# Vision tower on eight cores: the key-key and key-query products of a chunk made as one product of 256 columns

## The chip, the cores and the metric

The kernel runs on all 8 cores of one Trainium2 chip, two cores to an image, four images. The metric is the device time in microseconds (us) of the slowest core, the median of several executions. The engines are named as the profile names them: PE is the matrix engine (PEld its weight loads), DVE the vector engine, ACT the scalar engine, POOL the general-purpose engine, SP the engine that issues most transfers. All data are float32.

## What is computed

An image of 224 by 224 pixels is cut into 4 by 4 patches and embedded into 3137 tokens of 128 features. Then comes a gated delta attention over the tokens of one image, and a feed-forward part whose weights are mixed from eight experts. The part that matters here is the attention's core (`a`, `b` are per-token gates, `St` the 128 by 128 state):

```python
q = _l2norm(_silu(q_c))
k = _l2norm(_silu(k_c))
...
def step(St, inp):
    qt, kt, vt, at, bt = inp
    Sk = jnp.einsum('bij,bj->bi', St, kt)
    a = at[:, None, None]
    b = bt[:, None, None]
    Sn = a * (St - b * Sk[:, :, None] * kt[:, None, :]) + b * vt[:, :, None] * kt[:, None, :]
    ot = jnp.einsum('bij,bj->bi', Sn, qt)
    return (Sn, ot)
```

## The kernel before, in words

The 3137 tokens are 25 chunks of `C` = 128 tokens, the last one of 65. Both cores of an image run the embedding and the whole attention over all 25 chunks; the feed-forward part is split between them, 13 chunks to a core, in 8 units (`UNITS`).

The attention handles two chunks (`G` = 2) in a step, so there are 13 steps, the last with one chunk. Inside a chunk the recurrence over tokens is replaced by matrix work. The products K K^T and K Q^T of the chunk, scaled by decays, give the matrices `Bm` and `Pm`. The triangular system of `Bm` is inverted in six levels (`level_blocks` and `level_update`, lines 1618 to 1671), levels 1 to 4 of them in many products of 32 by 32. The inverse, the state and `Pm` then give the chunk's outputs and the next state (`keys_by_state`, `queries_by_state`, `solve`, `state_change`, `output_change`).

Seven stages of different steps are in flight together. In each turn every engine works through a list of small functions, written out by hand for it in `opening`, `steady`, `closing` and `last`; each function handles one stage of one step and waits on semaphores for what it needs. So each engine runs its instructions strictly in that written order. The names `e, f, i, jj, c, h, m` are the steps in the seven stages of the turn.

Around the change the data go as follows. One bank of PSUM serves a step: `kv_bank(s)`, bank 3 (bank 7 for step 1). PE puts there the products for keys and values (`keys_values`, lines 1713 and 1714, 256 columns each), ACT takes them to `kvg`; then PE puts the transposed keys into the bank's first half (`kt_turn`, line 1978) and the transposed queries into its second half (`q_turn`, lines 1770 and 1771). ACT reads both halves into the arrays `qT` (line 637, with SiLU) and `kT` (line 644), each with the two chunks of a step side by side. `kk_turn` (lines 1839 and 1840) then waits for `kT` and makes four products of 128 columns, two to a chunk: keys by keys into the bank's first half, keys by queries into its second. The stationary operand of both is the chunk's `kT`, loaded for each. DVE multiplies the halves by the decays: `b_turn` (line 1235) makes `Bm`, `p_turn` (line 1243) makes `Pm`. Other readers of `kT` and `qT` are `keys_by_state` (line 1679), `queries_by_state` (line 1687) and `qrows_turn` (line 1863, the queries turned back to rows).

In the profile each float32 product stands as two MATMUL and two LDWEIGHTS records, so 25 chunks give 50 records of line 1839, and in a timeline "x2" is one product.

Of the kernel before, what the change touches and what calls it, by code (L numbers as in the profile page):

```python
# [19 lines left out]
ALU = mybir.AluOpType  # L20
# [9 lines left out]
D = 128  # L30
C = 128
CHUNKS = -(-TOK // C)
LAST = TOK - C * (CHUNKS - 1)
G = 2
# [44 lines left out]
def need(engine, semaphore, value):  # L79

    if value > 0:
        engine.wait_ge(semaphore, value)


def chunks(s):

    return min(G, CHUNKS - G * s)


def on(s):  # L90
    return 0 <= s < STEPS
# [6 lines left out]
def vit_tower(nc, x, pick, embed, projections, biases, taps_kvq, norm_w, WoT, bo, gfc1_wT, gfc1_b, gfc2_wT, gfc2_b,  # L98
              W1, b1, W2, b2, ln_g, ln_b, tv_W1, tv_b1, tv_W2, tv_b2, tv_ln_g, tv_ln_b, out):
    ctx = ExitStack()  # L100
    with ctx:
        def sb(name, shape):
            return ctx.enter_context(nc.sbuf_tensor(name, shape, F32))

        def sbs(count, name, shape):
            return [sb(f"{name}{i}", shape) for i in range(count)]
# [55 lines left out]

        xs = sbs(2, "xs", [D, XS])
        kvg = sbs(5, "kvg", [D, G, 3 * D])
        kT = sbs(4, "kT", [D, G, C])
        qT = sbs(4, "qT", [D, G, C])
        decay = sb("decay", [D, G, C])
        cdecay = sb("cdecay", [D, G, C])
        Bm = sbs(3, "Bm", [D, G, C])
        Pm = sbs(4, "Pm", [D, G, C])  # L170
# [90 lines left out]
        def split(t, n, w):  # L261
            return t[:, 0:n * w].rearrange("p (b c) -> p b c", b=n)
# [13 lines left out]
        def kv_bank(s):  # L276
            return bank[7] if s < EARLY and s % 2 else bank[3]
# [12 lines left out]
            return s - 1 if 0 < s < EARLY else s  # L290

        alpha_bank = graw_bank = gate_bank
        kk_bank, kq_bank = kT_bank, q_bank
        st_bank = bank[5]
        out_bank = bank[6]

# [14 lines left out]
        def at(b, w=C):  # L311
            return slice(b * w, (b + 1) * w)
# [77 lines left out]
        def unit_slots(u):  # L390
            return range(UNIT_STARTS[u], UNIT_STARTS[u + 1])

        def rows(u):
            return LAST if u == UNITS - 1 else D
# [4 lines left out]
        def flat(t):  # L399
            return t.rearrange("p a c -> p (a c)")  # L400
# [545 lines left out]
        def _(dve):  # L946
# [8 lines left out]
            for t in xs:  # L955
                ins = nc.vector.memset(t[:, :], 0.0)
# [3 lines left out]
            for t in xs:  # L960
                ins = nc.vector.memset(t[64:128, HIST:XS], 1.0)
# [267 lines left out]
            def b_turn(e, f, i, jj, c, h, m):  # L1229
                if on(f):  # L1230
                    n = chunks(f)
                    dve.wait_ge(kk_ps, f + 1)
                    dve.wait_ge(cdecay_ready, f + 1)
                    need(dve, high_ps, 3 * (f - 2))
                    nc.vector.tensor_tensor(Bm[f % 3][:, 0:n, :], split(kk_bank(f), n, C), cdecay[:, 0:n, :], ALU.mult).then_inc(B_ready, 1)

            def p_turn(e, f, i, jj, c, h, m):
                if on(f):
                    n = chunks(f)
                    dve.wait_ge(kk_ps, f + 1)  # L1240
                    dve.wait_ge(cdecay_ready, f + 1)
                    need(dve, pz_ps, (f - 3) * G)
                    nc.vector.tensor_tensor(Pm[f % 4][:, 0:n, :], split(kq_bank(f), n, C), cdecay[:, 0:n, :], ALU.mult).then_inc(P_ready, 1)

            def stats2_turn(e, f, i, jj, c, h, m):
                if on(h):
# [143 lines left out]
            def opening(*stages):  # L1390
# [15 lines left out]
                new_blocks_3_turn(*stages)  # L1406
                gsl_turn(*stages)
                b_turn(*stages)
                pairs_turn(*stages)
                xinit_turn(*stages)  # L1410
# [4 lines left out]
                expo1_turn(*stages)  # L1415
                yinit_turn(*stages)
                p_turn(*stages)
                ab_turn(*stages)
                new_blocks_1_turn(*stages)
# [3 lines left out]
            def steady(*stages):  # L1423
# [19 lines left out]
                h1_turn(*stages)  # L1443
                gsl_turn(*stages)
                b_turn(*stages)
                p_turn(*stages)
                stats2_turn(*stages)
                pairs_turn(*stages)
# [17 lines left out]
            def closing(*stages):  # L1466
# [15 lines left out]
                new_blocks_5_turn(*stages)  # L1482
                h1_turn(*stages)
                b_turn(*stages)
                stats2_turn(*stages)
                pairs_turn(*stages)
# [10 lines left out]
                grow_3_turn(*stages)  # L1497
                keys_corrected_first_turn(*stages)
                p_turn(*stages)

            def last(*stages):
# [64 lines left out]
            for u in range(UNITS):  # L1566
                n, p = len(unit_slots(u)), rows(u)
# [7 lines left out]
                for t in range(n):  # L1575
                    ins = nc.vector.bn_stats(fst[0:p, t, :], res[u % 2][0:p, t, :])
# [4 lines left out]
                for t in range(n):  # L1581
                    ins = nc.vector.bn_aggr(fmv[u % 2][0:p, t, :], fst[0:p, t, :])
# [7 lines left out]
        def _(pe):  # L1590
            mm = nc.tensor.matmul
# [243 lines left out]
            def kk_turn(e, f, i, jj, c, h, m):  # L1835
                if on(i):
                    pe.wait_ge(kT_ready, i + 1)
                    for b in range(chunks(i)):
                        mm(kk_bank(i)[:, at(b)], kT[i % 4][:, b, :], kT[i % 4][:, b, :], start=True, stop=True)
                        ins = mm(kq_bank(i)[:, at(b)], kT[i % 4][:, b, :], qT[i % 4][:, b, :], start=True, stop=True)  # L1840
                    ins.then_inc(kk_ps, 1)

            def solve_second_turn(e, f, i, jj, c, h, m):
# [294 lines left out]
            for e in range(NE):  # L2138
                pe.wait_ge(ident_g_ready, e + 1)
                ins = mm(half1, ident_g[:, e, :], flat(tv1[:, e, HALF_FB:FB, :]), start=False, stop=(e == NE - 1))  # L2140
# [106 lines left out]
```

## Time and profile before

| what | value |
|---|---|
| median of 3 runs | 221.44 us (220.43 to 221.79) |
| profiled execution, whole time | 220.19 us |
| span of its slowest core, first to last instruction | 218.4 us (core 3 of 8; the others 215.1 to 217.9) |
| mean granted clock of PE on that core | 0.993 |
| busy share of the span | PE 95%, PEld 83%, DVE 82%, ACT 62%, POOL 43% |

The span is shorter than the whole time by 1.8 us, which lies before the first and after the last instruction. A busy share of PE says little alone, since products are pipelined and their ends are modelled: a product of 128 columns is recorded as lasting longer than the distance to the next one. How fast products follow one another is therefore read from the starts in the timeline, and whether PE waited is read from the idle column.

### The profile page before, as it was taken

How to read it: one execution, taken by the hardware profiler on the slowest of the kernel's cores; microseconds unless marked ns; L12 is line 12 of the kernel's file. 1: busy time of each engine (PE TensorE's matmuls, PEld its weight loads, DVE VectorE, ACT ScalarE, POOL GpSimd, SP SyncE). 2: the span in 40 equal slices, each digit the busy share in tenths (PEclk: the TensorE clock that was granted, in tenths of full speed). 3: DMA queues.
4: the chain of work that ended last, by engine and by line, in shares of the span. 5: the costliest groups of instructions: out<-in, count | busy, mean ns of one | idle time of the engine just before them, and what ended most of it. 6: DMA issues, size and time to landing. Idle time of an engine off the chain costs nothing.

```text
span 218.4 us, 9559 instructions; the slowest of 8 cores (215.1 to 218.4 us)
## 1 busy us (share of the span) xinstructions
PE 206.4 (95%) x3343; PEld 180.4 (83%) x3343; DVE 179.9 (82%) x842; ACT 136.4 (62%) x579; POOL 94.0 (43%) x255
## 2 busy tenths in 40 slices
PE   8988898999999999999999999999999998999990
PEld 7567687889998989899998999998887876889990
DVE  6476778687989899898989899899997856997795
ACT  2036474758588777778687777878567544593050
POOL 3715436343554626354554726364634522201232
PEclk9999999999999999999999999999999999999997
DMA  4466798200000000000000000000000000000111
GB/s 97 97 144 178 227 269 147 12 3 3 5 2 6 0 5 3 5 6 3 3 3 3 3 5 3 5 3 6 3 3 2 5 0 3 0 0 2 51 48 54
DMA packets 13900, 7.72 MB, mean 35 GB/s; under 512 B 5442, under 2 KB 12471, under 8 KB 13854
## 3 DMA queue, kind: packets, MB, share of 16 engines
q1 hardware_dynamic: 13456, 6.68, 12.5%
q10 hardware_dynamic: 398, 0.44, 1.0%
q8 instruction: 27, 0.44, 0.9%
q14 instruction: 19, 0.16, 0.3%
HBM read 6.30 MB, written 0.82 MB: 33 GB/s over the span
## 4 chain that ended last, share of the span: by engine, by line
PE 81%; issue 9%; POOL 5%; DVE 3%; ACT 1%; POOLq 0%; DVEq 0%; ACTq 0%
PE bank L1666 5%; PE bank L1643 4%; PE bank L1713 4%; PE bank L1714 4%; PE bank L2152 3%; PE bank L1699 3%; PE bank L1679 3%; PE bank L1693 3%; PE bank L1687 3%; PE bank L1874 3%; PE bank L1961 3%; PE bank L1762 3%; PE bank L1648 3%; PE bank L1705 3%; PE bank L1998 2%
## 5 line engine op out<-in xcount | busy, mean ns | idle before, releaser
L770 POOL TENSOR_TENSOR oscale<-ovar,half_neg 128x2 f32<-128x2 f32 (+1 forms) x13 | 9.0, 691 | 30.8 <-DVE ovar L1059 30.7
L1666 PE MATMUL bank<-Xd,newblk 32*32 32x32 f32 x800 | 16.7, 195 | 1.0 <-DVE newblk L1042 0.6
L1643 PE MATMUL bank<-Yd,Bm 32*32 32x32 f32 x800 | 16.6, 194 | 0.6 <-DVE Yd L1330 0.6
L1666 PEld LDWEIGHTS bank<-Xd,newblk 32*32 32x32 f32 x800 | 11.2, 106 | 5.8 <-DVE newblk L1042 1.2
L822 POOL TENSOR_TENSOR expo<-euler,logit 128x4 f32<-128x4 f32 x13 | 13.2, 1016 | 5.6 <-ACT logit L524 5.6
L1713 PE MATMUL bank<-SA,xs 128*128 128x256 f32 x50 | 15.4, 390 | 0.0
L943 POOL TENSOR_TENSOR frs<-fve,half_neg 128x2 f32<-128x2 f32 (+2 forms) x8 | 5.2, 649 | 23.6 <-DVE fve L1585 23.6
L1643 PEld LDWEIGHTS bank<-Yd,Bm 32*32 32x32 f32 x800 | 11.5, 105 | 4.6 <-DVE Yd L1330 1.0
L1714 PE MATMUL bank<-SB,xs 128*128 128x256 f32 x50 | 15.0, 382 | 0.0
L866 POOL COPY Y<-Yd 32x64 f32<-32x64 f32 (+1 forms) x26 | 5.9, 228 | 20.7 <-DVE Yd L1053 20.2
L497 ACT COPY xs<-xs 51x259 f32<-51x259 f32 (+1 forms) x13 | 5.2, 398 | 15.5 <-DVE xs L1206 15.5
L1081 DVE SCALAR_TENSOR_TENSOR state<-state,gsl,bank 128x128 f32<-128x128 f32 x25 | 8.5, 341 | 7.2 <-PE bank L1699 7.0
L1053 DVE STREAM_TRANSPOSE Yd<-Xd 128x64 f32<-128x64 f32 (+1 forms) x52 | 12.6, 243 | 1.8
L1042 DVE TENSOR_TENSOR newblk<-bank,masks 128x64 f32<-128x64 f32 (+1 forms) x52 | 11.0, 212 | 3.0 <-PE bank L1643 2.4
L879 POOL COPY X<-Xd 32x64 f32<-32x64 f32 (+1 forms) x52 | 11.8, 228 | 2.4
L2152 PE MATMUL bank<-kept,w1T 128*128 x64 | 12.2, 342 | 0.0
L732 ACT ACTIVATE hid<-bank,b1mix 128x256 f32<-128x256 f32 (+1 forms) x16 | 6.3, 448 | 8.9 <-PE bank L2152 8.9
L2152 PEld LDWEIGHTS bank<-kept,w1T 128*128 128x128 f32 x64 | 10.4, 190 | 1.3 <-issue 0.3
L1051 DVE TENSOR_TENSOR Xd<-bank,Xd 128x64 f32<-128x64 f32 (+1 forms) x52 | 11.0, 211 | 0.2
L1714 PEld LDWEIGHTS bank<-SB,xs 128*128 128x128 f32 x50 | 9.8, 196 | 1.4
L559 ACT ACTIVATE vt<-kvg,vshift,knorm 128x128 f32<-128x128 f32 x25 | 10.8, 478 | 0.0
L628 ACT ACTIVATE relu_h<-bank,gfc_bc 128x128 f32<-128x128 f32 (+1 forms) x25 | 8.9, 362 | 2.7 <-PE bank L1998 2.7
(222 smaller groups left out, 737.8 us busy)
## 6 DMA issues: line engine op xcount, KB each, us to landing
tv<-in_L_ffn_tv_W_dram SPq DMA_DIRECT2D x16, 256.0 KB
out_dram<-y SPq DMA_DIRECT2D x5, 128.0 KB, 1.8
xt<-in_x_dram SPq DMA_DIRECT2D x1, 331.5 KB
rhs_all<-in_projections_dram ACTq DMA_DIRECT2D x1, 257.0 KB
w1nat<-in_L_ffn_W_dram SPq DMA_DIRECT2D x1, 256.0 KB
w2nat<-in_L_ffn_W_dram SPq DMA_DIRECT2D x1, 256.0 KB
xt<-in_x_dram SPq DMA_DIRECT2D x1, 204.0 KB
cwA<-in_taps_dram SPq DMA_DIRECT2D x2, 96.0 KB
```

The lines of the kernel that those rows point to most:

```text
L559: ins = nc.scalar.activation(vt[jj % 2][:, b, :], kvg[jj % 5][:, b, D:2 * D], ACT.Identity, bias=vshift[:, b:b + 1], scale=knorm[jj % 3][: ...
L770: nc.gpsimd.tensor_tensor(oscale[:, 0:n], ovar[:, 0:n], half_neg[:, 0:n], ALU.pow).then_inc(oscale_ready, 1)
L822: nc.gpsimd.tensor_tensor(expo[:, :], euler[:, :], logit[:, :], ALU.pow).then_inc(expo_ready, 1)
L879: ins = nc.gpsimd.tensor_copy(X[jj % 2][sub(r), 0:n, sub(r)], Xd[jj % 3][sub(r), 0:n, :])
L1042: nc.vector.tensor_tensor(newblk[k][:, 0:n, :], split(blk, n, SUB), masks32[:, MASKED.index(k), :].unsqueeze(1).broadcast_to([D, n, SUB]), ...
L1051: nc.vector.tensor_tensor(Xd[s % 3][:, 0:n, :], split(level_ps(k)[1], n, SUB), Xd[s % 3][:, 0:n, :], ALU.add).then_inc(X_of, 1)
L1053: nc.vector.transpose(flat(Yd[s % 3][:, 0:n, :]), flat(Xd[s % 3][:, 0:n, :])).then_inc(Y_of, 1)
L1643: ins = mm(blk[sub(r), b], Bm[s % 3][sub(r), b, sub(r)], Yd[s % 3][sub(r), b, :], start=True, stop=True)
L1666: ins = mm(xps[sub(r), b], newblk[k][sub(r), b, :], Xd[s % 3][sub(r), b, :], start=True, stop=True)
L1713: mm(t, xs[f % 2][:, now:now + C], SA[:, 0:256], start=True, stop=False)
L1714: return mm(t, xs[f % 2][:, before:before + C], SB[:, 0:256], start=False, stop=True)
L2152: mm(hid_bank(k)[:, 0:n * w], w1T[:, k, :], flat(hnT_kept[:, bass.ds(first[0] + UNIT_STARTS[u], n), 0:w]), start=True, stop=True).then_inc ...
```

## The change

The arrays `kT` and `qT` become one array `kqT` with, for each chunk, the 128 columns of the keys and behind them the 128 columns of the queries. `kT` and `qT` stay as names of its two halves, so every other reader and writer keeps its code; a chunk's keys are still 128 contiguous columns, and the two chunks of a step lie 256 columns apart instead of 128. `kk_turn` makes one product of 256 columns for each chunk, with the chunk's keys as the stationary operand. In the bank the results then lie chunk by chunk, keys by keys and behind it keys by queries, so that `b_turn` and `p_turn` read two pieces of 128 columns each, 256 apart, where each read 256 contiguous columns before.

```diff
-        kT = sbs(4, "kT", [D, G, C])
-        qT = sbs(4, "qT", [D, G, C])
+        kqT = sbs(4, "kqT", [D, G, 2, C])
+        kT = [t[:, :, 0, :] for t in kqT]
+        qT = [t[:, :, 1, :] for t in kqT]
...
-        kk_bank, kq_bank = kT_bank, q_bank
+
+        def kk_kq(s, n):
+            t = kv_bank(s)[:, 0:n * 2 * C].rearrange("p (b t c) -> p b t c", b=n, t=2)
+            return t[:, :, 0, :], t[:, :, 1, :]
...
-                    nc.vector.tensor_tensor(Bm[f % 3][:, 0:n, :], split(kk_bank(f), n, C), cdecay[:, 0:n, :], ALU.mult).then_inc(B_ready, 1)
+                    nc.vector.tensor_tensor(Bm[f % 3][:, 0:n, :], kk_kq(f, n)[0], cdecay[:, 0:n, :], ALU.mult).then_inc(B_ready, 1)
...
-                    nc.vector.tensor_tensor(Pm[f % 4][:, 0:n, :], split(kq_bank(f), n, C), cdecay[:, 0:n, :], ALU.mult).then_inc(P_ready, 1)
+                    nc.vector.tensor_tensor(Pm[f % 4][:, 0:n, :], kk_kq(f, n)[1], cdecay[:, 0:n, :], ALU.mult).then_inc(P_ready, 1)
...
                     for b in range(chunks(i)):
-                        mm(kk_bank(i)[:, at(b)], kT[i % 4][:, b, :], kT[i % 4][:, b, :], start=True, stop=True)
-                        ins = mm(kq_bank(i)[:, at(b)], kT[i % 4][:, b, :], qT[i % 4][:, b, :], start=True, stop=True)
+                        ins = mm(kv_bank(i)[:, at(b, 2 * C)], kT[i % 4][:, b, :], kqT[i % 4][:, b, :, :].rearrange("p a c -> p (a c)"), start=True, stop=True)
                     ins.then_inc(kk_ps, 1)
```

On PE, in the fifth turn, the four products of step 2 stand between the transposed scales (`rstd`) and the 32 by 32 products of an inverse level; this is the order before, with what each instruction waits for.

```order
L1826 MATMUL bank<-ident,rstd 128x128
L1839 MATMUL bank<-kT 128x128 [waits kT_ready]
L1840 MATMUL bank<-qT,kT 128x128
L1839 MATMUL bank<-kT 128x128
L1840 MATMUL bank<-qT,kT 128x128
L1643 MATMUL bank<-Yd,Bm 32x32 [waits Ylow_ready]
```

The same place in the changed kernel, where lines 1830, 1647 and 1666 are what lines 1826, 1643 and 1662 were, and line 1843 holds the new product:

```order
L1830 MATMUL bank<-ident,rstd 128x128
L1843 MATMUL bank<-kqT 128x256 [waits kT_ready]
L1843 MATMUL bank<-kqT 128x256
L1647 MATMUL bank<-Yd,Bm 32x32 [waits Ylow_ready]
L1647 MATMUL bank<-Yd,Bm 32x32 x7
L1666 MATMUL bank<-N,Xd 32x32 [waits high_ready]
```

Four products have become two in the same place, behind the same wait; no other instruction of PE, DVE, ACT, POOL or SP changes its place.

## Rows read from the trace of the kernel before

**Rows 1.** The page's busy table: engine, busy us, share of the span, instructions.

```profile
PE 206.4 (95%) x3343; PEld 180.4 (83%) x3343; DVE 179.9 (82%) x842; ACT 136.4 (62%) x579; POOL 94.0 (43%) x255
```

**Rows 2.** Windows of core 3: stretch, its length, busy by engine, PE clock, DMA.

```profile
18.00:36.00 18.00, 15.96 (x321) 12.70 (x322) 13.14 (x70) 10.47 (x48) 7.64 (x15) 1.00 0.84 230
36.00:60.00 24.00, 23.54 (x484) 21.33 (x483) 19.43 (x96) 16.06 (x71) 11.56 (x34) 1.00 0.12 10
...
96.00:108.00 12.00, 12.00 (x246) 10.90 (x245) 10.87 (x55) 9.34 (x43) 6.09 (x17) 1.00 0.01 3
108.00:120.00 12.00, 12.00 (x246) 10.90 (x245) 10.91 (x55) 9.15 (x43) 6.09 (x17) 1.00 0.01 3
...
156.00:180.00 24.00, 23.16 (x303) 18.80 (x300) 18.79 (x88) 15.12 (x66) 10.51 (x32) 1.00 0.01 2
```

**Rows 3.** PE's groups by form, 60 to 144 us: busy, mean ns, idle before.

```profile
L1713 PE MATMUL bank<-SA,xs 128*128 128x256 f32 x28 | 8.4, 380 | 0.0
...
L1839 PE MATMUL bank<-kT 128*128 128x128 f32 x24 | 4.6, 275 | 0.0
L1840 PE MATMUL bank<-qT,kT 128*128 128x128 f32 x24 | 4.6, 275 | 0.0
```

**Rows 4.** Timeline of PE, 107.7 to 112.9 us: start, duration, instructions.

```profile
108.25 0.39 PE L1839 MATMUL bank<-kT 128*128 128x128 f32 x2
108.47 0.39 PE L1840 MATMUL bank<-qT,kT 128*128 128x128 f32 x2
108.70 0.39 PE L1839 MATMUL bank<-kT 128*128 128x128 f32 x2
108.92 0.39 PE L1840 MATMUL bank<-qT,kT 128*128 128x128 f32 x2
109.14 0.39 PE L1693 MATMUL bank<-Rn,X 128*128 128x128 f32 x2
...
110.59 0.59 PE L1713 MATMUL bank<-SA,xs 128*128 128x256 f32 x2
111.02 0.59 PE L1714 MATMUL bank<-SB,xs 128*128 128x256 f32 x2
111.45 0.38 PE L1705 MATMUL bank<-Zn,Pm 128*128 128x128 f32 x2
111.67 0.60 PE L1713 MATMUL bank<-SA,xs 128*128 128x256 f32 x2
112.11 0.59 PE L1714 MATMUL bank<-SB,xs 128*128 128x256 f32 x2
112.54 0.38 PE L1699 MATMUL bank<-Zn,kd 128*128 128x128 f32 x2
```

**Rows 5.** Timeline of PE's weight loads, 103 to 120 us, same columns.

```profile
108.14 0.30 PEld L1839 LDWEIGHTS bank<-kT 128*128 128x128 f32 x2
108.36 0.30 PEld L1840 LDWEIGHTS bank<-qT,kT 128*128 128x128 f32 x2
```

**Rows 6.** Chain of waits in order of time, 100 to 125 us: start, us, what.

```profile
108.41 0.22 PE bank L1839 x2
...
109.08 0.22 PE bank L1840 x2
...
109.93 0.37 PE bank L1863 x2
...
120.67 0.22 PE bank L1839 x2
```

**Rows 7.** Timeline of PE, 18 to 36 us: products of step 0.

```profile
19.57 0.39 PE L1840 MATMUL bank<-qT,kT 128*128 128x128 f32 x2
19.86 0.71 PE L1874 MATMUL bank<-SA,xs 128*128 128x130 f32 x4
```

**Rows 8.** Chain of waits, 0 to 36 us: ACT's copy of the patches.

```profile
19.40 0.42 ACT xs L497
```

**Rows 9.** DVE's groups by form, whole span: busy, mean ns, idle before, releasers.

```profile
L1235 DVE TENSOR_TENSOR Bm<-bank,cdecay 128x256 f32<-128x256 f32 x12 | 5.1, 423 | 1.2 <-ACT cdecay L489 0.9 <-PE bank L1840 0.3
...
L1036 DVE COPY N<-bank 64x128 f32<-64x128 f32 x12 | 3.5, 296 | 0.6 <-PE bank L1648 0.2
...
L1235 DVE TENSOR_TENSOR Bm<-bank,cdecay 128x128 f32<-128x128 f32 x1 | 0.3, 290 | 0.0
```

**Rows 10.** Line 1243 on DVE: duration ns min/median/max.

```profile
L1243 DVE TENSOR_TENSOR Pm<-bank,cdecay x13: 278/414/415, 22.7 to 159.9; 128x256 f32<-128x256 f32 x12, 128x128 f32<-128x128 f32 x1
```

**Rows 11.** Four lines of ACT: duration ns min/median/max.

```profile
L568 ACT ACTIVATE kvg<-bank x13: 255/357/384, 15.7 to 148.8; 128x256 f32<-128x256 f32 x12, 128x128 f32<-128x128 f32 x1
L541 ACT ACTIVATE kvg<-bank x13: 263/370/381, 12.9 to 147.4; 128x256 f32<-128x256 f32 x12, 128x128 f32<-128x128 f32 x1
L637 ACT ACTIVATE qT<-bank x13: 273/383/385, 17.5 to 152.6; 128x256 f32<-128x256 f32 x12, 128x128 f32<-128x128 f32 x1
L644 ACT COPY kT<-bank x13: 271/367/368, 17.8 to 152.8; 128x256 f32<-128x256 f32 x12, 128x128 f32<-128x128 f32 x1
```

## Prediction

> **What bounds the kernel now.** I read the busy table first [rows 1]: PE leads with 206.4 us of the 218.4 us span, DVE follows with 179.9. A modelled busy share proves nothing, so next came the windows, to see where PE leads [rows 2]. In the steady stretch, from 60 to 156 us, PE is busy 12.00 of every 12.00 us at a granted clock of 1.00 (the 2.4 GHz level); two of its eight windows stand there, with DVE busy 10.87 to 10.91 and ACT 9.15 to 9.34. From 36 to 60 us it is 23.54 of 24. In the opening (18 to 36 us) and towards the end of the attention (156 to 180 us) PE is at 15.96 of 18 and 23.16 of 24. Third, the groups of PE between 60 and 144 us [rows 3]: the idle column is 0.0 in each of the three rows. So in the steady stretch the end is set by the sum of what PE has to stream, product behind product, and time taken from a product there is taken from the span one for one. Nothing that DVE, ACT or a transfer does there is late.
>
> What a product costs PE is the distance from its start to the next start, not its recorded duration [rows 4]. The four products of a step start at 108.25, 108.47, 108.70 and 108.92, the next work at 109.14: 0.89 us for four, 0.2225 each. Two products of 256 columns take from 110.59 to 111.45, 0.86 us, and the next two from 111.67 to 112.54, 0.87 us: 0.43 to 0.435 each. The recorded durations of a record (275 and 380 ns, rows 3) would say 2 x 275 = 550 against 380, which is the misleading number here: most of what it counts overlaps the next product.
>
> **The change part by part.**
>
> Removed on PE: in each step four products of 128 columns, added two of 256. That is 0.89 us against 0.86 to 0.87, so 0.02 to 0.03 us less for a step of two chunks; I take 0.025, or 0.0125 for a chunk. The columns streamed are the same, and they are nearly all of the cost: twice the columns take 1.94 times as long.
>
> Also removed: 25 of 50 loads of the same keys, two load records each. Where did they lie? The loads for the second product run from 108.36 to 108.66 [rows 5], while the first product, begun at 108.25, is streaming until 108.47 and the second is already under way [rows 4]. They lie beside streaming work, and the pace of 0.2225 shows no room for a load of its own. I cost them at nothing; the cover is the streaming of the product ahead. If that cover were missing, a load would show as it does behind a group of 32 by 32 products: on the chain of waits line 1863, a product of 128 columns behind such a group, holds 0.37 us where line 1840, behind one of its own size, holds 0.22 [rows 6]. That difference, 0.15 us, also contains the change of shape, so it is an upper bound for one exposed load. The lower bound is nothing, and I take nothing, since line 1840 is the very product whose load goes.
>
> At this place a rule of the Trainium skill speaks another way. TensorE: Matmul & The Clock Gate, section "Back-to-back issue gap", gives the sustained spacing of load-and-product pairs as set by both, about 81 ns at 128 columns and 131 ns at 512. An estimate by that page, on the straight line between the two, is 98 ns at 256 columns, 64 ns less than two products of 128; with two records to a product and 25 chunks that is 3.2 us, and the time would be 217.9 us. The trace does not agree: halving its pace per product, a record of 128 columns costs 111 ns and one of 256 costs 217 [rows 4].
>
> Where the saving counts: 12 steps have two chunks and the last has one, 12.5 steps' worth. In step 0 it is lost, because the last of the four products starts at 19.57 and the next work, at 19.86 [rows 7], waits for ACT's copy of the patches, which runs from 19.40 to 19.82 [rows 8]. Products at the pace above would end at 19.79 before and some 0.02 earlier after; PE would wait that much longer. This leaves 11.5 x 0.025 = 0.29 us. If it counted from 36 to 156 us alone, some ten steps, it would be 0.25; if the larger 0.03 held everywhere, 0.38.
>
> Reads and writes in two pieces. ACT now writes `qT` and `kT` in pieces of 128 columns that lie 256 apart. Lines 568 and 541 on ACT already read the bank and write `kvg` in such pieces, with a median of 357 and 370 ns, against 383 and 367 ns for the contiguous forms of lines 637 and 644 [rows 11]. The two-piece form lies between 26 ns cheaper and 3 ns dearer; I take nothing. DVE now reads the bank in two pieces for `Bm` and `Pm`, and no row of DVE shows just that. The upper bound is that two pieces cost two instructions: for `Bm` 2 x 290 - 423 = 157 ns [rows 9], for `Pm` 2 x 278 - 414 = 142 ns [rows 10], together 0.30 us for a step. For the lower bound, ACT's rows give 26 ns less for an instruction, 0.05 us for a step. The nearest row is line 1036, which writes 64 partitions in two pieces of 64 columns and takes 296 ns [rows 9], as against 290 for 128 columns in one piece: 6 ns more. I take nothing. Even the upper bound is covered in the steady stretch, where DVE has 1.1 us to spare in 12 us [rows 2]. It is not covered in the opening, where chains run through `Bm`: 3 steps there would be 0.9 us.
>
> Waits: none is added. `kk_turn` waited for the keys before and does so now, and ACT writes the keys behind the queries, so the queries are there too. `Bm` waited for these products 0.3 us in the whole run [rows 9]; arriving 0.02 us earlier is worth less than that in total.
>
> The sum: -0.29 (products) + 0 (loads) + 0 (pieces) = -0.3 us. On the profiled execution, 220.19 us whole and 218.4 in its span, that makes 219.9. The median of the runs shown is 221.44, 1.25 us above the profiled execution, so the forecast to be compared with it is 221.44 - 0.3 = 221.1 us. A difference under 1%, some 2.2 us, is about what a measurement of this kernel cannot tell from none.
>
> **The rivals.**
>
> The loads are not hidden after all (faster). Each chunk loses one product's load, two records; at the upper bound of 0.15 us for a product, 25 x 0.15 = 3.75 us, the time would be 217.4 with the 0.3 of the pace (-1.8%). For it speaks that PEld is busy 83% of the span [rows 1], so loads are close to being a bound of their own and a few fewer might let later ones start sooner. Against it speaks the pace: 128 columns cost half of what 256 cost, which leaves no exposed load to save.
>
> The two-piece reads make DVE late (slower). Place: lines 1235 and 1243, 12 steps; price: up to 0.30 us a step. From the point where DVE's extra work exceeds what it has to spare in a step, it delays the inverse levels, and PE waits. If every step paid in full, 12 x 0.30 = 3.6 us, the time would be 224.7 (+1.5%). Against it stand 1.1 us of spare time in 12 us, and line 1036. If the opening alone paid, 0.9 us, it would be 222.0; with three steps at the end, where PE also waits at times, 222.9. Both are within 1%.
>
> The saving is swallowed (no change). PE streams 0.3 us less, but the opening and the tail keep their waits on DVE, POOL and ACT, which give it back: 221.4. By time alone that cannot be told from the forecast. That the change does not do what it says is excluded by the order of PE: four products have become two of 256 columns.
>
> **How the numbers follow.** I give the forecast, with a saving of 0.2 to 0.4 us, 0.70; the swallowed saving 0.14; two-piece reads with a price within 1% 0.05 and over 1% 0.04; exposed loads 0.07, of which 0.05 lie beyond 1%. So faster by over 1% has 0.05, within 1% 0.70 + 0.14 + 0.05 + 0.02 = 0.91, slower 0.04. The range should hold 8 in 10. Its upper end reaches from 221.1 past the opening's 0.9 us to half of the six steps' further 0.9, 222.5. Its lower end takes a little over a third of the loads' 3.75 us, 219.7. The runs of the kernel before, 220.43 to 221.79, lie inside.
>
> **What would show it.** In the changed kernel's timeline the two products of a step should start about 0.435 us apart, and the next work 0.86 to 0.87 us behind the first of them. The loads of line 1843 should fall to 50 records, and the busy time of PEld by 5 us or more (50 records at the pace of 0.11), with nothing of that in the span. The steady turn, 12.26 us from one step's `kk_turn` to the next on the chain (108.41 to 120.67, rows 6), should become 12.23 to 12.24. `Bm` and `Pm` should stay at 420 and 410 ns and the two ACT lines at 370 to 385. Wrong would be a product of 256 columns whose follower starts under 0.40 us behind it (the loads had cost time), `Bm` over 500 ns, or idle time of PE in front of line 1647 or in the steady stretch at all.

## The result: slower by about 1%, outside the predicted range

| | kernel before | changed kernel |
|---|---|---|
| median of 4 runs | 220.94 us (220.06 to 221.79) | 222.70 us (222.05 to 224.80) |
| profiled execution, whole time | 220.19 us | 222.74 us |
| span of the slowest core | 218.4 us (core 3) | 220.8 us (core 3) |

The ratio of the changed kernel to the one before is 1.0107, with a 95% interval of 1.0059 to 1.0155. The forecast was 221.1 us, with a range of 219.7 to 222.5 and a chance of 0.04 for slower by over 1%; the median lies 0.2 us above the range. A second set of the unedited kernel (12 runs, `after_same` below) gave a median of 222.44 us, just inside the range, against 220.33 for the kernel before. Its ratio is 1.0031 (0.9986 to 1.0076), as the comparison leaves out runs more than 1.5% above a kernel's fastest: two at 241.94 and 248.18 us, in which cores of one die had a clock down to 0.82 and 0.84, and four of 222.47 to 224.97 us. With these four put back, the mean of ten runs is 222.07 us against 220.58 for the kernel before, 0.7% more. The first interval excludes no change and the second does not; all three figures point to slower, by 0.3 to 1.1%.

**What came as predicted.** In the steady stretch the timeline of PE shows the two products of a step 0.87 us ahead of the next work, where four took 0.89 [rows 4]:

```profile
110.49 0.61 PE L1766 MATMUL bank<-Wo_T,ogT 128*128 128x128 f32 x4
110.93 1.03 PE L1843 MATMUL bank<-kqT 128*128 128x256 f32 x4
111.80 0.39 PE L1697 MATMUL bank<-Rn,X 128*128 128x128 f32 x2
```

On the chain of waits (start, us, what) one turn of the steady stretch goes from 111.10 to 123.32, 12.22 us, where it was 12.26 [rows 6]:

```profile
111.10 0.87 PE bank L1843 x4
...
123.32 0.86 PE bank L1843 x4
```

DVE's two reads of the bank, by form, cost what they cost in one piece [rows 9, 10], and the two lines of ACT too [rows 11]:

```profile
L1239 DVE TENSOR_TENSOR Bm<-bank,cdecay 128x256 f32<-128x256 f32 x12 | 5.1, 423 | 2.1 <-PE bank L1843 1.1 <-ACT cdecay L493 0.9
...
L1247 DVE TENSOR_TENSOR Pm<-bank,cdecay 128x256 f32<-128x256 f32 x12 | 4.9, 410 | 0.0
```

```profile
L641 ACT ACTIVATE kqT<-bank x13: 270/383/383, 17.2 to 155.1; 128x256 f32<-128x256 f32 x12, 128x128 f32<-128x128 f32 x1
L648 ACT COPY kqT<-bank x13: 268/367/368, 17.5 to 155.3; 128x256 f32<-128x256 f32 x12, 128x128 f32<-128x128 f32 x1
```

**Where the time went.** The busy table, beside [rows 1], has no engine that does more; only the span has grown:

```profile
span 220.8 us, 9459 instructions; the slowest of 8 cores (216.1 to 220.8 us)
...
PE 206.2 (93%) x3293; PEld 178.5 (81%) x3293; DVE 179.7 (81%) x842; ACT 136.5 (62%) x579; POOL 94.0 (43%) x255
```

The cores tell that it is not all of them: the median of a die stands at 217.7 us, core 1 at 216.9, and the one core that sets the time has the lowest granted clock.

```profile
core 1: 216.9 us, clock 0.987
...
core 3: 220.8 us, clock 0.975
...
die 0 (median of its cores): 217.7 us, clock 0.985
die 1 (median of its cores): 217.7 us, clock 0.983
```

The windows of core 3 (as in [rows 2]) put the loss into the opening. From 96 us on PE is as full as before; from 18 to 36 us it is busy 15.31 us where it was 15.96, and from 36 to 60 us the granted clock is 0.86 where it was 1.00. The finer windows below them narrow it down to 32 to 44 us:

```profile
18.00:36.00 18.00, 15.31 (x280) 11.59 (x280) 12.35 (x64) 9.82 (x45) 6.94 (x13) 0.99 0.91 242
36.00:60.00 24.00, 23.56 (x442) 20.55 (x441) 17.59 (x90) 14.86 (x66) 10.40 (x29) 0.86 0.08 5
...
96.00:108.00 12.00, 12.00 (x243) 10.80 (x242) 10.81 (x55) 9.24 (x42) 6.04 (x18) 1.00 0.02 4
...
32.00:36.00 4.00, 2.48 (x86) 1.59 (x71) 2.21 (x15) 0.92 (x4) 0.89 (x2) 0.97 1.01 233
36.00:40.00 4.00, 3.56 (x68) 2.64 (x67) 2.39 (x12) 1.79 (x5) 3.13 (x11) 0.50 0.43 16
40.00:44.00 4.00, 4.00 (x23) 3.60 (x18) 1.82 (x10) 2.35 (x12) 1.01 (x1) 0.67 0.01 2
```

In the kernel before the same windows of core 3 show a full clock:

```profile
32.00:36.00 4.00, 3.34 (x121) 2.32 (x120) 3.28 (x21) 1.65 (x8) 1.34 (x4) 1.00 0.95 228
36.00:40.00 4.00, 4.00 (x53) 3.63 (x53) 2.94 (x13) 2.80 (x14) 3.72 (x10) 1.00 0.65 39
```

The timeline of PE on core 3 of the changed kernel shows what stands there. In the last column is the idle time before an instruction and what ended it:

```profile
34.10 0.24 PE L1670 MATMUL bank<-Xd,newblk 32*32 32x32 f32 x8
35.58 0.43 PE L1670 MATMUL bank<-Xd,newblk 32*32 32x32 f32 x24 [1.23 <-issue]
36.45 0.32 PE L1650 MATMUL bank<-Yd,Bm 32*32 32x32 f32 x4 [0.44 <-DVE Yd L1057]
...
37.55 1.91 PE L1843 MATMUL bank<-kqT 128*128 128x256 f32 x4
39.40 0.44 PE L1647 MATMUL bank<-Yd,Bm 32*32 32x32 f32 x16
```

PE stops for 1.23 us in the middle of a loop of equal products, between the fourth and the fifth of 16 (two records each), and nothing that the profile shows releases it ("issue"). What hangs on those products is then late at DVE, another 0.44 us. Then the clock falls to the lower of its levels, 1.2 GHz (0.50): the two products of 256 columns take 1.85 us (37.55 to 39.40) instead of 0.87. Up to the stop this core was ahead: line 1774 begins at 32.90 us here, and the same products, line 1770, at 33.23 in the kernel before. Set against that kernel, the products of this step begin 1.42 us late (37.55 against 36.13) and those of the next step 2.99 us late, first before, then changed:

```profile
47.26 0.39 PE L1839 MATMUL bank<-kT 128*128 128x128 f32 x2
```

```profile
50.25 1.03 PE L1843 MATMUL bank<-kqT 128*128 128x256 f32 x4
```

Between 36.45 and 50.25 us PE waits for nothing, and its granted clock is 0.50 from 36 to 42 us. The products of the steady step at 111.10 are 2.69 us late against 108.41 [rows 6]. The span is 2.4 us longer.

Core 1 has the same stop (1.00 us at line 1670, then 0.49 us for DVE), keeps a clock of 1.00 behind it, and ends at 216.9 us:

```profile
33.66 0.39 PE L1670 MATMUL bank<-Xd,newblk 32*32 32x32 f32 x24 [1.00 <-issue]
34.54 0.31 PE L1650 MATMUL bank<-Yd,Bm 32*32 32x32 f32 x8 [0.49 <-DVE Yd L1057]
...
36.00:40.00 4.00, 3.88 (x65) 3.28 (x64) 2.77 (x13) 3.51 (x15) 2.95 (x7) 1.00 0.32 12
```

**What the place has in common.** Windows that begin at 0 count the weight loads from the start of the program (the second number with an x). While core 3 stands, the count stays at 336; while core 1 stands, at another time, it also stays at 336:

```profile
0.00:34.20 34.20, 28.69 (x335) 21.46 (x336) 23.59 (x123) 14.32 (x62) 14.22 (x40) 0.95 0.74 178
0.00:35.40 35.40, 28.84 (x335) 21.50 (x336) 23.88 (x125) 14.83 (x63) 14.36 (x40) 0.95 0.75 177
...
0.00:32.70 32.70, 29.31 (x335) 22.38 (x336) 23.52 (x124) 14.50 (x63) 14.60 (x40) 0.95 0.70 178
0.00:33.60 33.60, 29.31 (x335) 22.38 (x336) 23.78 (x125) 14.83 (x63) 14.60 (x40) 0.95 0.71 180
```

So it is a place in PE's instructions rather than in time. In the kernel before, three cores stand as well, for 0.4 to 0.9 us, but at the count of 461; at 336 its longest stop is 0.3 us. This is core 3:

```profile
41.17 0.31 PE L1666 MATMUL bank<-Xd,newblk 32*32 32x32 f32 x10 [0.47 <-issue]
...
0.00:41.00 41.00, 36.58 (x461) 28.49 (x461) 28.44 (x147) 19.12 (x81) 18.63 (x52) 1.00 0.66 156
```

The changed kernel's stops at 461, 0.5 to 0.8 us on cores 0, 1 and 5, are about the same. What is new are those at 336.

PE's instructions are brought in by a queue of their own. The page lists it for the changed kernel as

```profile
q8 instruction: 26, 0.43, 0.8%
```

(packets, MB, share), and for the kernel before as

```profile
q8 instruction: 27, 0.44, 0.9%
```

0.43 MB in 26 packets are 16.5 KB each, and 3293 products with as many loads are 253 records to a packet. That is the theory which the experiments had to test. PE gets its instructions in blocks of some 125 load-and-product pairs; those around pair 336 and 461 are needed between 34 and 41 us and fetched while SP's sixteen loads of expert weights keep the DMA engines full (share 0.91 from 18 to 36 us); and a block that comes late makes PE stand. A step now has 8 records fewer (4 products, 4 loads). The boundaries stay at the same count and so fall later in the work; the stretch between pairs 211 and 336 was passed in about 6.9 us on core 3 before and in 6.4 us after, which leaves the block less time to arrive.

The Trainium skill, Runtime: NRT & Kernel Launch, section "Instruction fetch mechanics", says that the stream is refilled in blocks of 16 KiB, 256 instructions, while the current ones run, and that the cost of crossing a boundary is mostly hidden. The trace agrees on the size of the blocks, and on the cost where PE shows 0.0 idle time in the steady stretch; in the opening it differs, with 1.23 us at one boundary.

The rival theories: the layout (reads and writes in two pieces); and the wide product itself, which might pull the clock down.

### The profile page after: what moved, and what is told of

It reads as the page before. It is cut to its first block, busy times and chain, and to the rows that moved or that the text cites. A ratio compares the mean times of both kernels' runs of the same rounds, so it can differ in the third digit from the quotient of the medians.

```text
span 220.8 us, 9459 instructions; the slowest of 8 cores (216.1 to 220.8 us)
## 1 busy us (share of the span) xinstructions
PE 206.2 (93%) x3293; PEld 178.5 (81%) x3293; DVE 179.7 (81%) x842; ACT 136.5 (62%) x579; POOL 94.0 (43%) x255
## 4 chain that ended last, share of the span: by engine, by line
PE 79%; issue 10%; POOL 6%; DVE 3%; ACT 1%; POOLq 0%; DVEq 0%; ACTq 0%
PE bank L1670 5%; PE bank L1843 5%; PE bank L1717 4%; PE bank L1647 4%; PE bank L1718 4%; PE bank L2155 3%; PE bank L1703 3%; PE bank L1683 3%; PE bank L1697 3%; PE bank L1691 3%; PE bank L1964 3%; PE bank L1877 3%; PE bank L1766 3%; PE bank L1652 3%; PE bank L1709 3%
## 5 line engine op out<-in xcount | busy, mean ns | idle before, releaser
L1670 PE MATMUL bank<-Xd,newblk 32*32 32x32 f32 x800 | 16.5, 195 | 1.6 <-issue 1.2
L1717 PE MATMUL bank<-SA,xs 128*128 128x256 f32 x50 | 16.0, 403 | 1.4 <-DVE SA L1000 1.4
L1718 PE MATMUL bank<-SB,xs 128*128 128x256 f32 x50 | 16.0, 403 | 0.0
L1843 PE MATMUL bank<-kqT 128*128 128x256 f32 x50 | 13.8, 400 | 0.0
L853 POOL TENSOR_SCALAR var1e<-mv 128x2 f32<-128x2 f32 (+1 forms) x13 | 2.5, 191 | 20.5 <-DVE mv L1121 20.4
```

The costliest lines, as they stand in the source:

```text
L1670: ins = mm(xps[sub(r), b], newblk[k][sub(r), b, :], Xd[s % 3][sub(r), b, :], start=True, stop=True)
L1717: mm(t, xs[f % 2][:, now:now + C], SA[:, 0:256], start=True, stop=False)
L1718: return mm(t, xs[f % 2][:, before:before + C], SB[:, 0:256], start=False, stop=True)
L1843: ins = mm(kv_bank(i)[:, at(b, 2 * C)], kT[i % 4][:, b, :], kqT[i % 4][:, b, :, :].rearrange("p a c -> p (a c)"), start=True, stop=True)
```

## The experiments

For reference, the kernel before had a median of 220.33 us in the first set (`after_same` to `after_spread`), 220.56 in the second (`after_fill6` to `before_spread`), 221.45 in the third (`fill17_spread`, `after_late`) and 220.46 in the fourth (`before_late`, `after_late2`).

**The changed kernel again, unedited** (`after_same`).

> The changed kernel again, unedited. Chance: if the 1.07% were luck of a few runs, the ratio to the kernel before lies at 0.999 (1.000 within 0.005), and runs of both kernels show a core with a mean clock under 0.98 about equally often. Instruction blocks (PE's instructions arrive in blocks of 16 KB; with fewer instructions in a step, the block that has to arrive at about 33 us is needed 0.6 us sooner, PE waits for it in some cores, and its clock is then granted at half for 3 to 7 us): ratio 1.007 to 1.013 again, and in most runs one core with a clock of 0.96 to 0.975, which is the slowest.

Measured: the ratio of 1.0031 (0.9986 to 1.0076) and the median of 222.44 us told of above. The core spans say what the mean hides: over the ten runs the median over all cores is 217.2 us, against 217.3 in the kernel before, but the mean of the slowest core is 220.0 against 218.8. The typical core is not slower; the slowest is. What was expected of blocks, a slowest core with a clock of 0.96 to 0.975 in most runs, stood in two of the ten, and in two of 35 of the kernel before. So the lower clock is not what most of these runs have in common. In the profiled run core 5 stands 1.2 us at line 1670 and then has a clock of 0.57 from 36 to 40 us, with a span of 221.5 us.

**The new layout with the old products** (`layout_only`): the array `kqT` and the reads in two pieces stay, the products are four of 128 columns again, so that PE's instruction count is that of the kernel before.

```diff
-                        ins = mm(kv_bank(i)[:, at(b, 2 * C)], kT[i % 4][:, b, :], kqT[i % 4][:, b, :, :].rearrange("p a c -> p (a c)"), start=True, stop=True)
+                        for half in (0, 1):
+                            ins = mm(kv_bank(i)[:, at(2 * b + half)], kT[i % 4][:, b, :], kqT[i % 4][:, b, half, :], start=True, stop=True)
```

> The array kqT and the two-piece reads and writes stay, but a step has four products of 128 columns again, so PE has as many instructions as before. Layout (two-piece reads or writes are what costs): ratio 1.007 to 1.013, as the changed kernel. Instruction blocks, or the products of 256 columns themselves: ratio 1.000 within 0.004, and Bm and Pm at 415 to 425 ns.

Measured: 221.07 us, ratio 1.001 (0.9977 to 1.0043). DVE's group is as in both other kernels:

```profile
L1239 DVE TENSOR_TENSOR Bm<-bank,cdecay 128x256 f32<-128x256 f32 x12 | 5.1, 423 | 1.2 <-ACT cdecay L493 0.9 <-PE bank L1844 0.3
```

and no core stands longer than 0.3 us at line 1670. Its time can't be told from the 1.0031 of the changed kernel's second set, but with the reads at the same price and the stops at 336 gone, the layout is out as their cause; what remains is the merged product or the instructions that went with it.

**The wide product with the count filled up** (`padded`): in one inverse level the first of four 32 by 32 products is made twice, which puts back two products to a step (the second writes the same values).

```diff
-                        for r in range(SUBS):
+                        for r in ((0, 0, 1, 2, 3) if k == 1 else range(SUBS)):
```

> The changed kernel with one product of 32 by 32 in the first inverse level made twice for each chunk (the same result written twice), which gives PE as many instructions in each step as before, for about 0.02 us a chunk. Instruction blocks: the boundaries lie where they lay, and the ratio is 1.000 to 1.003 (0.5 us for the extra products, 0.3 us saved). Products of 256 columns themselves (less weight loading lets the clock fall): ratio 1.008 to 1.015, as the changed kernel and a little more.

Measured: 221.02 us, 1.0024 (0.9993 to 1.0054), as expected in time. But it proves little. The products put back stand elsewhere in the step, so the boundary at 336 isn't where it was, and core 6 still stands, now at pair 461:

```profile
41.82 0.26 PE L1670 MATMUL bank<-Xd,newblk 32*32 32x32 f32 x6 [1.33 <-issue]
...
0.00:40.50 40.50, 35.50 (x461) 26.92 (x461) 28.36 (x147) 18.90 (x80) 18.57 (x52) 0.92 0.67 157
0.00:41.60 41.60, 35.50 (x461) 26.92 (x461) 28.51 (x147) 19.73 (x84) 18.57 (x52) 0.92 0.65 153
```

What it adds is the distance: 461 is 125 behind 336.

**The expert loads held back** (`after_spread`): SP waits for a step of the attention ahead of each expert's two loads, so they no longer fill the opening.

```diff
             for e in range(NE):
+                sp.wait_ge(gsl_ready, e + 4)
                 sp.dma_start(flat(tv1[:, e]), tv_W1[e]).then_inc(fw_in, 16)
```

> The changed kernel with the sixteen loads of the experts' weights, which fill the transfer engines until about 40 us, held back: each pair waits for one more step's gates, from step 3 on. Instruction blocks: the block needed at 33 us arrives early, no wait of PE for instructions over 0.3 us there, no clock drop at 35 us; ratio 0.985 to 1.000. Products of 256 columns themselves: the opening is as dense as before, the clock drops remain, ratio 1.005 to 1.013. A price of its own: if blocks now arrive late behind the held-back loads in the steady stretch, PE waits there and the ratio is over 1.01 with PE idle between 60 and 140 us.

Measured: 220.95 us, 1.0016 (0.9984 to 1.0048), a little above the range expected. Between 20 and 60 us the waits without a releaser are gone on all eight cores, but for one of 0.3 us that every kernel has. The windows of core 0 show the DMA share at 0.01 where it was full, and 0.16 later, in the steady stretch, where PE stays at 12.00 of 12.00:

```profile
30.00:36.00 6.00, 5.29 (x158) 3.97 (x158) 5.09 (x28) 2.81 (x10) 3.25 (x12) 1.00 0.01 4
...
60.00:72.00 12.00, 12.00 (x243) 10.82 (x242) 10.79 (x55) 9.18 (x41) 6.15 (x17) 1.00 0.16 43
```

No core's clock falls at 36 us, and the cores of the profiled run end at 214.9 to 217.9 us. So the stops at 336 and 461 need the transfers. One came back where the last of the held-back loads run: 0.3 us on core 0, at 141 us.

**The boundaries moved by hand.** Products of one column (`ones`, 32 by 32) are put into the opening ahead of the first step; their results are overwritten. Nothing else changes, so a theory of the wide product or of the layout expects no more than the time of these products. Six of them (`after_fill6`) move the boundaries 12 pairs earlier in the work, 17 (`after_fill17`) 34 pairs. The third kernel is the one before, with its old products and 16 of these (`before_fill16`).

```diff
             def alpha_turn(e, f, i, jj, c, h, m):
+                if f == 0:
+                    for _ in range(6):
+                        mm(bank[0][0:SUB, 0:1], ones[0:SUB, 0:SUB], ones[0:SUB, 0:1], start=True, stop=True)
```

> The changed kernel with six extra products of 32 by 32 and one column ahead of the first transposes of the gates, where PE waits anyway (they write a place that is overwritten later). They move every later block boundary 12 weight loads earlier in the work. By the starts in the trace of the run with held-back loads, PE then has 7.7 us between the boundaries at loads 211 and 336, in place of 6.4, and 6.1 as before from 336 to 461. Instruction blocks: waits for instructions at load 336 under 0.3 us on nearly all cores, no clock drop at 35 to 43 us, ratio 0.996 to 1.002. Products of 256 columns themselves: nothing changes, ratio 1.003 to 1.012.

> The same with seventeen extra products, 34 loads: PE then has 5.8 us from load 211 to 336 and 5.0 from 336 to 461, the shortest found. Instruction blocks: waits at load 336 of 0.5 us or more on at least half of the cores, more at 461 as well, clock drops at 33 to 43 us on two or more cores, ratio 1.010 to 1.03. Products of 256 columns themselves, or chance: ratio 1.003 to 1.012, as the changed kernel.

> The kernel before, its products of 128 columns untouched, with sixteen such extra products (32 loads): 6.0 us from load 211 to 336 and 5.0 from 336 to 461 by its own trace, in place of 7.0 and 6.1. Instruction blocks: the shift alone makes it slower, ratio 1.007 to 1.03, with waits for instructions at loads 336 and 461 and clock drops behind them. Products of 256 columns themselves, or the layout: ratio 1.000 within 0.003.

Measured: six 221.05 us, 1.0033 (1.0001 to 1.0066), just above the range expected, with no stop over 0.6 us on any core; 17 in the changed kernel 223.65, 1.0154 (1.0117 to 1.0191), with stops of 0.5 us or more on three cores at the boundary at 336, where at least four were expected, and on six at the next; 16 in the kernel before 225.83, 1.0213 (1.0154 to 1.0272). The last is the sharpest: without any part of the change, 16 tiny products cost 5.3 us. On its core 5 PE stands for 2.94 us between two 32 by 32 products, with the load count at 463 throughout, and half clock follows:

```profile
38.09 0.25 PE L1662 MATMUL bank<-N,Xd 32*32 32x32 f32 x3
41.28 0.31 PE L1669 MATMUL bank<-Xd,N 32*32 32x32 f32 x7 [2.94 <-issue]
...
0.00:38.60 38.60, 32.42 (x462) 25.14 (x463) 26.33 (x137) 16.37 (x68) 16.44 (x47) 0.96 0.69 165
0.00:41.00 41.00, 32.42 (x462) 25.14 (x463) 27.71 (x144) 16.64 (x68) 17.65 (x51) 0.96 0.65 155
...
42.00:44.00 2.00, 2.00 (x8) 1.82 (x8) 0.00 (x0) 0.87 (x5) 0.68 (x1) 0.50 0.00 0
```

**The kernel before with its expert loads held back** (`before_spread`): the edit of `after_spread`.

> The kernel before with the sixteen loads of the experts' weights held back in the same way. Instruction blocks: no wait for instructions over 0.3 us in the opening; what is left between this and the changed kernel with the same edit is the pace of the products, 0.3 us: ratio 0.998 to 1.004, and core spans counted from the first product of step 0 0.2 to 0.5 us longer than there. Products of 256 columns themselves: this kernel is faster than the changed one with the same edit by 0.5% or more.

Measured: 221.35 us, 1.0008 (0.9969 to 1.0046). The waits in the opening are gone, but four cores stand at another place, for 0.4 to 0.7 us at 140 to 144 us, all with the load count at 2544. The last of the held-back loads run just ahead of it. On core 1:

```profile
142.76 0.23 PE L1667 MATMUL bank<-Xd,newblk 32*32 32x32 f32 x5 [0.69 <-issue]
...
132.00:138.00 6.00, 6.00 (x101) 5.53 (x100) 4.99 (x26) 5.06 (x24) 3.12 (x7) 1.00 0.55 89
138.00:142.00 4.00, 4.00 (x90) 3.36 (x90) 3.85 (x22) 3.23 (x16) 1.47 (x3) 1.00 0.30 8
...
0.00:142.70 142.70, 135.43 (x2543) 118.97 (x2544) 119.22 (x603) 96.55 (x427) 69.64 (x191) 1.00 0.20 47
```

The kernel before has no stop there. So the stops moved with the loads, which is the price that the expectation of `after_spread` names, and this run can't show what is won by losing those of the opening. The cores without a stop take 198.5 to 198.9 us from step 0's first product of `kk_turn` to the last instruction, those of `after_spread` 198.1 to 198.4: core against core 0.1 to 0.8 us less with the merged product, where 0.2 to 0.5 were expected.

**The 17 products and the held-back loads together** (`fill17_spread`): if the products themselves are what costs, the time stays; if it is the blocks among the transfers, it goes.

> The changed kernel with the seventeen extra products, whose block boundaries lie worst, and with the loads of the experts' weights held back. Instruction blocks: a boundary costs only where its block arrives late, and none does now, so the 1.5% are gone: ratio 0.999 to 1.005, no wait for instructions over 0.3 us at loads 336 to 340 and 461 to 464. The extra products themselves are what costs: ratio 1.010 to 1.02, as without the held-back loads.

Measured: 221.98 us, 1.0039 (1.0008 to 1.0070), down from 1.0154. Between 20 and 60 us no core has a wait without a releaser but the common one of 0.3 to 0.4 us; at 143 to 146 us five cores stand for 0.5 to 0.8 us, again at 2544. What is left, about 0.4%, holds these too and bounds what the products cost by themselves.

The longest waits of PE without a releaser between 20 and 60 us, from the view of waits of each core's profiled run (without the 0.3 to 0.4 us at line 1770, or what it became, that every kernel has), stand in this order from core 0 to core 7:

```text
before          0    0.9  0    0.5  0    0    0    0.4
changed         0.8  1.0  0    1.2  0    0.5  0    0
after_same      0.2  0.4  0.7  0.7  1.6  1.2  0.4  0
layout_only     0    0.2  0    0    0    0.2  0    0
padded          0.5  0    0    0.8  0    0    1.3  0
after_fill17    0.3  1.2  0.8  2.8  2.2  0.6  1.1  1.9
before_fill16   1.6  2.7  0.7  0    2.7  2.9  0.8  1.3
after_fill6     0    0    0    0.6  0.6  0    0    0
after_spread    0    0    0    0    0    0    0    0
before_spread   0    0    0    0    0    0    0    0
fill17_spread   0    0    0    0    0    0    0    0
```

Behind 60 us, up to 156, only kernels with held-back loads have any, all at 140 to 146 us: `after_spread` and `after_late2` 0.3 us on one core, `before_spread` 0.4 to 0.7 on four, `fill17_spread` 0.5 to 0.8 on five, `before_late` 0.7 on four, `after_late` none. The waits follow the position of the instructions and go where the transfers go, whichever form the products have.

**The blocks themselves.** The packets of the instruction queue have times of their own in the trace. On core 3 of the changed kernel the queue moves nothing from 24 to 33 us and one packet between 33.0 and 34.2 us; on core 5 of `before_fill16` nothing from 33 to 38.7 and one packet between 38.7 and 39.8 us:

```profile
q8 instruction: 1, 0.02, 5.3%
```

```profile
q8 instruction: 1, 0.02, 5.2%
```

PE goes on at 35.58 and at 41.28 us. On the seven cores of these two profiled runs that stand for 1 us or more at pair 336 or 463, PE goes on 1.2 to 1.6 us behind the end of such a packet. Next is where PE was when the packet began, counted in loads from the start, on cores 0 to 7, and under it the stop at the boundary that follows:

```text
changed, boundary 336         235  309  269  309  270  270  273  235
  stop, us                      0  1.0    0  1.2    0    0    0    0
before_fill16, boundary 463   440  463  351  383  463  463  399  437
  stop, us                    1.6  2.7    0    0  2.7  2.9    0  1.3
after_spread, boundary 336    221  221  228  230  228  226  221  230
  stop, us                      0    0    0    0    0    0    0    0
before, boundary 336          242  314  294  277  243  313  238  289
  stop, us                      0  0.3    0    0    0    0    0    0
before, boundary 461          408  449  439  448  439  445  439  447
  stop, us                      0  0.9    0  0.5    0    0    0  0.4
```

With the transfers held back, the packet begins 10 to 19 pairs behind the boundary ahead of it (211). Among full DMA engines it begins 24 to 98 pairs behind it in the changed kernel, and the cores where it begins last are those that stand. In `before_fill16` and in the kernel before, at both of its boundaries, the order is the same: no core stands whose packet began earlier than that of one that doesn't.

**A version that might win** (`after_late`, then `before_late` and a repeat, `after_late2`): beside the held-back expert loads, SP also waits for the gates of the first two steps ahead of the small loads of the feed-forward part.

```diff
+            sp.wait_ge(gsl_ready, 2)
             for dst, src in ffn_small:
                 sp.dma_start(dst, src).then_inc(fw_in, 16)
             for e in range(NE):
+                sp.wait_ge(gsl_ready, e + 4)
```

> The changed kernel with the loads of the experts' weights held back as before and the feed-forward part's other loads held until the gates of step 1 are done, so that they do not share the transfer engines with the first steps' patches and weights either. With the waits for blocks gone, the slowest core is the one whose first steps begin last (its first product of step 0 at 19 to 20 us in place of 17). If those loads delay it: ratio 0.985 to 0.998. If not: 0.998 to 1.004, as with the experts' weights alone.

> The kernel before with both groups of loads held back. Instruction blocks: its waits for instructions, up to 1.1 us on some cores, go, and the products keep their pace: ratio 0.997 to 1.001, 0.2 to 0.6 us longer than the changed kernel with the same edit. If the held-back loads were all of the gain there, the two give the same time within 0.1%.

> The changed kernel with both groups of loads held back, once more, beside the other. Ratio 0.995 to 0.999 if the first measurement holds.

Measured: `after_late` 220.84 us, 0.9973 (0.9946 to 0.9999); the repeat 220.38, 0.9988 (0.9954 to 1.0021); `before_late` 221.26, 1.0019 (0.9983 to 1.0056), a little above the range expected. The first steps don't begin earlier than with `after_spread`, so that part of the expectation fell. In their common set the merged product is ahead of the four by 0.88 us in the medians, with intervals that overlap. That agrees in sign with the forecast saving of 0.3 us and doesn't prove it, as four cores of `before_late` also stand for 0.7 us at 140 to 144 us; no version beats the kernel before by more than 0.1 to 0.3%.

## Why the prediction was wrong, step by step

- **What bounds the kernel.** Held for the steady stretch: PE 12.00 of 12.00, and a saving there reaches the span.
- **The products.** Held: 0.87 us for two against 0.89 for four, and a turn of 12.22 us against a forecast of 12.23 to 12.24. The other time worked out there, 217.9 us, took off the 0.3 us of the pace a second time: 221.44 - 3.2 is 218.2. The measured pace speaks against both.
- **The loads.** Their cost was put at nothing, and nothing came of them. But PEld's busy time fell by 1.9 us (180.4 to 178.5), not by 5 or more. That estimate took the pace for each of the 50 records; as loads overlap one another in the records, four groups of 0.30 us begun 0.22 apart [rows 5] cover 0.96 us and the four records of the changed kernel 0.73 (110.82 to 111.55 in its timeline), so 0.23 for a step and 2.9 in all were to be had. The loads of the neighbours overlap them too: behind the end of the load ahead, and before the next one starts, 0.80 us are left in the kernel before (108.23 to 109.03) and 0.64 in the changed one (110.91 to 111.55), 0.16 for a step and 2.0 in all, beside the 1.9 measured.
- **The pieces.** Held: 423 and 410 ns.
- **"Waits: none is added."** This is the step that failed, and the sum with it: "-0.29 (products) + 0 (loads) + 0 (pieces)" has no term for the instructions themselves. No wait was added in the code. In the machine, fewer instructions ahead of a block's boundary moved the boundary in the work, into a stretch where the block was late: 1.23 us on core 3, and then 1.57 us more up to the next step, while the clock was low (2.99 - 1.42). That the stop comes from the position of the instructions among full DMA engines is shown by `before_fill16` (slower without the change) and by `after_spread` and `fill17_spread` (gone from the opening without the transfers, and back in part where these then ran). That the thing that is late is an instruction block is shown by the packets: the cores that stand are those whose packet began last, and they go on 1.2 to 1.6 us behind its end.
- **The evidence was there.** The stretch from 36 to 60 us was read as 23.54 of 24 us [rows 2], and the missing 0.46 us weren't opened: they are the stop of core 3 at pair 461, 0.47 us without a releaser at line 1666, behind a DMA share of 0.65 from 36 to 40 us. Core 1 had 0.9 there. The sign named as wrong, idle time in front of line 1647, did appear (0.8 us on core 0, at pair 461), but no rival stood behind it.
- **The rivals.** None of the three happened. The chance for slower was all given to DVE's reads, whose price was nothing.

Still open: why a packet begins so late even where this core's own transfers have thinned out (share 0.13 from 38 to 42 us on core 5 of `before_fill16`); why the clock falls behind some stops and not behind others (cores 3 and 1 of the changed kernel), which cores a late block hits in a given run, and so how large the slowdown is on average: 1.0107 in one set and 1.0031 in the other, as one core of eight decides a run's time. How much of these ratios the stops make is not shown either. Only one run of each kernel has a trace, and cores also differ in when their first step begins: step 0's first product of `kk_turn` starts at 16.4 to 18.9 us before, at 17.0 to 20.2 in the changed kernel and at 17.0 to 20.4 in `layout_only`.

## What to carry to other kernels

An edit that changes how many instructions an engine has also changes where its instruction blocks begin, in all that follows; when local pieces sum to a few tenths of a microsecond, that shift can be the largest term. Look in the profile of before for idle time of the bounding engine in the middle of a loop of equal products with "issue" as its end, and at the DMA share there: where both stand, give a change of instruction count a rival of its own, priced at such a wait. Where the transfers in that stretch aren't needed yet, hold them back before judging an edit by its time, and look whether the stops have moved to where the loads went, as they did here at 140 to 146 us.

## What the runs showed of the hardware

- Stops of PE without a releaser of up to 2.94 us between 30 and 43 us, with the load count standing at or within a few of 336 and 461, while the DMA engines were full or some us after. From 60 to 72 us, at a DMA share of 0.16, there were none; at 140 to 146 us, behind a share of 0.55 (132 to 138 us, core 1 of `before_spread`), there were some of 0.3 to 0.8 us.
- An instruction packet of some 16.5 KB that began 24 to 98 pairs behind a boundary among full DMA engines, and 10 to 19 behind it without them; PE went on 1.2 to 1.6 us behind the end of the packet it stood for.
- Behind some of these stops the granted clock stood at 0.50 (the 1.2 GHz level) for some microseconds: 36 to 42 us on core 3 of the changed kernel, 42 to 44 us on core 5 of `before_fill16`. On that first core a stop of 1.23 us thus made the work of the next step 3.0 us late.
- 16 products of one column in the kernel before cost 2.1% by their place in the stream; 17 in the changed kernel cost 1.5%, and 0.4% with the experts' loads held back.
